# Second attention of a graph network: gathers and scatters in one phase, edge scores and places moved into it

### What is the reference?

```python
x_norm = layernorm(x, g1, be1)
q, k, v = (x_norm @ W + b for W, b in ((Wq, bq), (Wk, bk), (Wv, bv)))     # 8 heads of 16
scores = einsum('ehd,ehd->eh', q[src], k[tgt]) / sqrt(16)
scores = scores + (edge_attr_128 @ Wc + bc)                               # edge scores
p = exp(scores - segment_max(scores, tgt)[tgt])
probs = p / segment_sum(p, tgt)[tgt]
messages = (probs[:, :, None] * v[tgt]).reshape(E, 128)
out = zeros_like(x).at[src].add(messages) @ Wo + bo
x = x + out
x = x + relu(layernorm(x, g2, be2) @ W1 + b1) @ W2 + b2
```

### Which lines change?

The records' load, the copy of the counts and the stage of places and edge scores are gone from the second attention's path. The two phases of the attention become one:

- The messages' room is zeroed by 25 DMAs from ScalarE's queue in an early phase (`count_inversions`); only GpSimd waits for them, ahead of the first scatter.
- The weights of the second attention and the sources' indices are loaded during the norms (`beside`).
- Edge scores are worked out tile by tile on TensorE from the edge attributes, and VectorE adds them to the reduced products.
- Places by source are worked out in 25 chunks of 16 tiles: two ahead of the gathers, the others during the scatters.
- Message slots go from 8 to 6, and share the space of the gathers' ring.

```diff
 count_inversions:
+            @block.scalar
+            def _(act):
+                rows = g.messages.rearrange("(n p t) m -> n p t m", n=ZERO_PIECES, t=SRC_TILES)
+                for n in range(ZERO_PIECES):
+                    act.dma_start(rows[n], spread(g.zeros[:], 1, SRC_TILES)).then_inc(g.cleared, 16)
 ...
 attention, GpSimd, behind the gathers:
+                pool.wait_ge(g.cleared, 16 * ZERO_PIECES)
+                for m in range(QUADS):
+                    q = QUADS - 1 - m
+                    slot = m % MSG_SLOTS
+                    pool.wait_ge(placed, chunk_of(q) + 1)
+                    pool.wait_ge(weighed, m + 1)
+                    pool.wait_ge(named, m + 1)
+                    for t in tiles_of(q):
+                        nc.gpsimd.indirect_dma_start(
+                            out=g.messages, out_offset=bass.IndirectOffsetOnAxis(ap=g.pos[:, t:t + 1], axis=0),
+                            in_=sent[:, slot, t % QUAD, :], in_offset=None).then_inc(scattered[slot], 16)
 ...
 attention, TensorE:
+                def score_edges(n, q):
+                    pe.wait_ge(edges_in[n % EDGE_SLOTS], 16 * (n // EDGE_SLOTS + 1))
+                    wait(pe, summed, n - 1)
+                    for t in tiles_of(q):
+                        at = t % QUAD
+                        mm = t_.matmul(vals[n % 2][:, 0, at * HEADS1:(at + 1) * HEADS1], edges[:, n % EDGE_SLOTS, at * P:(at + 1) * P], g.wc[:],
+                                       start=True, stop=True)
+                    mm.then_inc(edged, 1)
+
+                def count_keys_above(c):
+                    first, n = key_chunk(c)
+                    to = near_rows[c % 2].rearrange("p t d -> p (t d)")[:, 0:n * BLOCKS]
+                    pe.wait_ge(keys_marked, c + 1)
+                    wait(pe, placed, c - 1)
+                    if c >= KEYS_FIRST:
+                        pe.wait_ge(scored, QUADS)
+                    t_.matmul(to, g.tri_bf[:], key_oh[:, 0:n * BLOCKS], start=True, stop=False)
+                    of = KEY_CHUNKS - 1 - c
+                    for a in range(2):
+                        mm = t_.matmul(to, g.ident_bf[0:KEY_CHUNKS, of:of + 1].to_broadcast([KEY_CHUNKS, P]),
+                                       base_parts[:, a, :, 0:n].rearrange("c g t -> c t g"), start=False, stop=(a == 1))
+                    mm.then_inc(counted, 1)
 ...
+                pe.wait_ge(summed, QUADS)
+                for m in range(QUADS):
+                    q, seq = QUADS - 1 - m, QUADS + m
+                    pe.wait_ge(oht_in[seq % SHEETS], 16 * (seq // SHEETS + 1))
+                    pe.wait_ge(divided, BLOCKS - FIRST[q * QUAD])
+                    wait(pe, weighed, m - 1)
+                    for j in range(4):
+                        if j < len(tiles_of(q)):
+                            expand(seq, q, tiles_of(q)[j], vals[m % 2], g.v_parts)
+                        side(SEND_FROM + 4 * m + j)
+                    for name, c in keys_at.get(m, ()):
+                        if name == "place_keys":
+                            count_keys_above(c)
 ...
 attention, VectorE:
                 def reduce(q):
...
-                    v.tensor_reduce(score[:, :, q * QUAD:q * QUAD + n, :].rearrange("p a t h -> p t a h"),
-                                    prod[:, place(q) % 2, 0:n].rearrange("p t (a h d) -> p t a h d", a=HALVES, h=HEADS0), X, ALU.add)\
+                    ch(v.tensor_reduce(reduced[:, half, 0:n], prod[:, half, 0:n].rearrange("p t (h d) -> p t h d", h=HEADS1), X, ALU.add))
+                    dve.wait_ge(edged, place(q) + 1)
+                    by_half = lambda ap: ap.rearrange("p t (a h) -> p a t h", a=HALVES)
+                    of_edges = vals[half][:, 0, 0:n * HEADS1].rearrange("p (t h) -> p t h", h=HEADS1)
+                    v.tensor_tensor(score[:, :, q * QUAD:q * QUAD + n, :], by_half(reduced[:, half, 0:n]), by_half(of_edges), ALU.add)\
                         .then_inc(summed, 1)
+                def keep_places(c):
+                    first, n = key_chunk(c)
+                    to = key_pos[:, 0:n * BLOCKS]
+                    dve.wait_ge(counted, c + 1)
+                    dve.wait_ge(keys_marked, c + 1)
+                    ch(v.tensor_tensor(to, near_rows[c % 2].rearrange("p t d -> p (t d)")[:, 0:n * BLOCKS], key_oh[:, 0:n * BLOCKS],
+                                       ALU.mult))
+                    ch(v.tensor_reduce(key_sum[:, 0:n], to.rearrange("p (t g) -> p t g", g=BLOCKS), X, ALU.add))
+                    v.tensor_copy(g.pos[:, first:first + n], key_sum[:, 0:n]).then_inc(placed, 1)
 ...
 window_attention:
+    mix_layers(nc, g, "mix", beside=[
+        (g.wqkv[:], g.ins["w_qkv"]), (g.src_idx[:], g.ins["edge_cols"][:, 0:TILES]), (g.wo[:], g.ins["w_o"]), (g.w1[:], g.ins["w_1"]),
+        (g.w2[:], g.ins["w_2"])])
     with nc.sbuf_tensor("q_parts_window1", [P, BLOCKS, 3, D], BF16) as g.q_parts:
-        with nc.sbuf_tensor("src_keys_w", [P, TILES], F32) as g.keys, nc.sbuf_tensor("before_w", [P, 1 + BLOCKS * TILES], F32) as before:
-            digits(nc, g, 0, "src_block_w", shift=7)
-            read_counts(nc, g, before)
-            place_keys(nc, g, BLOCKS, before, "place_w", positions=g.pos, edge_attributes=True, by_tile=True)
-        mix_layers(nc, g, "mix")
         plain_tables(nc, g, g.xa, whole_values=True)
-        with nc.sbuf_tensor("v_parts_w", [P, BLOCKS, 3, D], BF16) as g.v_parts, nc.sbuf_tensor("probs_w", [P, TILES, HEADS1], F32) as g.probs:
-            attention_scores(nc, g, g.w)
-            scatter_values(nc, g)
-        finish_blocks(nc, g, out)
+        with nc.sbuf_tensor("v_parts_w", [P, BLOCKS, 3, D], BF16) as g.v_parts, \
+                nc.sbuf_tensor("probs_w", [P, TILES, HEADS1], F32) as g.probs:
+            attention(nc, g, g.w)
+    finish_blocks(nc, g, out)
```

More of the change, by code:

```diff
@@ L346, in _ @@
                 ch(v.memset(g.ones[:], 1.0))
+                ch(v.memset(g.zeros[:], 0.0))
                 ch(v.tensor_copy(g.tri_bf[:], g.tri[:]))
@@ L441, in _ @@
                 sp.dma_start(g.counts, at[:, 0:BLOCKS * TILES]).then_inc(sent, 16)
-                sp.wait_ge(sent, 16)
+                sp.wait_ge(made, 1)
+                sp.dma_start(g.starts, first[:]).then_inc(sent, 16)
+                sp.wait_ge(sent, 32)
             @block.vector
@@ L446, in _ @@
                 v, ch = nc.vector, Chain(dve, made)
+                ch(v.tensor_copy(first[:], at[:, 0:BLOCKS * TILES:TILES]))
                 ch(v.tensor_tensor(many[:], at[:, TILES:1 + BLOCKS * TILES:TILES], at[:, 0:BLOCKS * TILES:TILES], ALU.subtract))
@@ L452, in _ @@
                 ch(v.tensor_copy(g.unordered[:], total[:, 0:1]))
[L455 to L474, removed]
 def digits(nc, g, word, name, and_with=None, shift=None):
@@ L897, in scalar, with norm_phase @@
             self.nc.scalar.activation(self.st[:, 4, :], self.st[:, 3, :], ACT.Sqrt).then_inc(self.std_ready, 1)
-def norm_phase(nc, g, name, work, norms, load=None):
+def norm_phase(nc, g, name, work, norms, load=None, beside=()):
     with Phase(nc, name) as p:
@@ L911, in _ @@
                     sp.dma_start(*load).then_inc(ln.loaded, 16)
+                    for to, of in beside:
+                        sp.dma_start(to, of).then_inc(ln.beside, 16)
+                    wait(sp, ln.beside, 16 * len(beside))
             @block.vector
@@ L2366, with key_chunk, chunk_of, key_stages @@
 HALVES = 2
-BIASES = 4
 SOFTEN1 = (("scores", 0), ("ends", 1), ("back", 2), ("raise", 3), ("probs", 4))
 SHEETS = 3
+EDGE_SLOTS = 3
 OH_LATE = 2
-MSG_SLOTS = 8
-LOADED_BLOCKS = 3
-CLOSE = (("take", 4), ("turn_sums", 5), ("project", 6), ("root", 7), ("normalise", 8), ("turn_normed", 9), ("open", 10), ("close", 12))
+MSG_SLOTS = 6
+KEY_TILES = 16
+KEY_CHUNKS = -(-TILES // KEY_TILES)
+KEYS_FIRST = 2
+KEYS_AHEAD = 6
+SEND_FROM = 4 * (QUADS + 1)
+def key_chunk(c):
+    first = (KEY_CHUNKS - 1 - c) * KEY_TILES
+    return first, min(first + KEY_TILES, TILES) - first
+def chunk_of(q):
+    return KEY_CHUNKS - 1 - q * QUAD // KEY_TILES
+def key_stages():
+    at = {}
+    for c in range(KEYS_FIRST, KEY_CHUNKS):
+        first, n = key_chunk(c)
+        m = place((first + n - 1) // QUAD)
+        at.setdefault(m - KEYS_AHEAD, []).append(("mark_keys", c))
+        at.setdefault(m - KEYS_AHEAD + 1, []).append(("place_keys", c))
+    return at
 def make_attention_plan():
@@ L2384, in make_attention_plan @@
     soften = adding = 0
+    divided_at = {}
     for k, grp in enumerate(GROUPS_OF):
@@ L2397, in make_attention_plan @@
                 put(adding, "divide", BLOCKS - 1 - b, 0)
-    order = lambda stage: stage[0] != "sum"
+                divided_at[b] = adding
     for k, i, _, q, _, _ in ITEM_LIST:
@@ L2402, in make_attention_plan, with attention @@
                 assert place(GROUPS_OF[k].lo // QUAD) <= place(later) + OH_LATE
-    return {u: sorted(stages, key=order) for u, stages in at.items()}
-def attention_scores(nc, g, w):
+    for q in range(QUADS):
```

(130 more changed lines are left out.)

158 lines of the change are left out of this document (44 added, 114 removed).

### What does the profiler show before the change?

How to read it: one execution, slowest core, us unless ns; L and a number is a source line. 1 busy time by engine, 2 the same in 40 slices (tenths; PEclk the granted TensorE clock), 3 DMA queues, 4 the chain that set the end, 5 groups by cost and what they waited for, 6 DMA issues and landing times. The chain is left out here.

```text
span 2985.4 us, 43711 instructions
## 1 busy us (share of the span) xinstructions
PE 1817.9 (61%) x14461; PEld 1499.5 (50%) x14462; DVE 1674.0 (56%) x4303; ACT 783.1 (26%) x1807; POOL 1532.2 (51%) x1569
## 2 busy tenths in 40 slices
PE   1297878888775778775458056666645443331587
PEld 0276767777674667664411035555544433320587
DVE  6654666777673677775455857777764111110464
ACT  2132565654431444331136000000000000000122
POOL 0002774655672777777200037777774777777100
PEclk9998899988885788787679565555656555555799
DMA  2034654555552565555267036665653333221443
GB/s 102 17 158 165 189 185 168 170 180 163 165 153 88 175 194 180 175 168 157 74 220 212 23 109 192 195 189 182 200 162 120 96 97 92 86 80 60 147 165 106
DMA packets 204230, 429.69 MB, mean 144 GB/s; under 512 B 41342, under 2 KB 122963, under 8 KB 200179
## 3 DMA queue, kind: packets, MB, share of 16 engines
q1 hardware_dynamic: 132900, 245.57, 24.6%
q0 software_dynamic: 62560, 154.65, 18.2%
q10 hardware_dynamic: 8560, 26.81, 2.3%
HBM read 291.50 MB, written 135.37 MB: 143 GB/s over the span
## 5 line engine op out<-in xcount | busy, mean ns | idle before, releaser
L1981 POOL DMA_INDIRECT stream_ring<-rel_tab,rel_idx x391 | 403.1, 1031 | 488.7 <-POOLq L279 273.9
L2461 POOL DMA_INDIRECT attend_ring<-q_tab,src_idx x391 | 370.4, 947 | 433.2 <-POOLq L279 314.4
L1981 POOL DMA_INDIRECT stream_ring<-next_tab,rel_idx x391 | 384.1, 982 | 169.5 <-issue 115.4
L2776 POOL DMA_INDIRECT messages<-spread_values_ring,pos x391 | 374.4, 957 | 148.1 <-issue 118.0
L2002 PE MATMUL stream_near_rows<-q_parts_window,stream_oht 128*128 128x128 bf16 x3294 | 327.2, 243 | 46.4 <-DVE layer_weights L2124 32.2
L2741 PE MATMUL spread_values_value_rows<-v_parts_w,spread_values_oht 128*128 128x128 bf16 x1647 | 175.0, 293 | 269.4 <-DVE spread_values_ring L2755 259.6
L2002 PEld LDWEIGHTS stream_near_rows<-q_parts_window,stream_oht 128*128 128x128 bf16 x3294 | 265.0, 111 | 77.8 <-issue 52.0
L2741 PEld LDWEIGHTS spread_values_value_rows<-v_parts_w,spread_values_oht 128*128 128x128 bf16 x1647 | 154.0, 135 | 290.2 <-issue 279.0
L2755 DVE TENSOR_TENSOR spread_values_ring<-spread_values_value_rows,probs_w 128x512 f32<-128x512 f32 (+1 forms) x98 | 67.7, 691 | 391.7 <-DMA messages<-spread_values_ring,pos 380.1
L2509 PE MATMUL attend_near_rows<-q_parts_window,attend_oht 128*128 128x128 bf16 x1647 | 200.1, 290 | 49.8 <-DVE layer_weights L2585 38.9
L2040 PE MATMUL stream_sums<-stream_ring,layer_weights 128*128 128x132 f32 x1152 | 198.6, 322 | 13.1 <-DVE stream_ring L2175 10.3
(11 more groups left out here) (340 smaller groups left out, 3784.8 us busy)
## 6 DMA issues: line engine op xcount, KB each, us to landing
messages<-layer_weights SPq DMA_DIRECT2D x51, 550.0 KB
finish_msgs<-messages SPq DMA_DIRECT2D x25, 1122.0 KB
place_w_ea<-edge_attr SPq DMA_DIRECT2D x56, 448.0 KB
rel_tab<-tab_tab SPq DMA_DIRECT2D x25, 768.0 KB
next_tab<-layer_weights ACTq DMA_DIRECT2D x25, 768.0 KB
stream_ring<-rel_tab,rel_idx POOLq DMA_INDIRECT x391
stream_ring<-next_tab,rel_idx POOLq DMA_INDIRECT x391
attend_ring<-q_tab,src_idx POOLq DMA_INDIRECT x391
```

The costliest lines, as they stand in the source:

```text
L1981: nc.gpsimd.indirect_dma_start(out=ring[:, at_ring(t), 0:2 * D], out_offset=None, in_=tab_in, in_offset=bass.IndirectOffsetOnAxis(ap=g.rel ...
L2461: nc.gpsimd.indirect_dma_start(out=ring[:, at_ring(t), :], out_offset=None, in_=g.q_tab, in_offset=bass.IndirectOffsetOnAxis(ap=g.src_idx[ ...
L2776: nc.gpsimd.indirect_dma_start(out=g.messages, out_offset=bass.IndirectOffsetOnAxis(ap=g.pos[:, t:t + 1], axis=0), in_=ring[:, slot, t % Q ...
```

### What were the times without the change?

| | us |
|---|---|
| median of 3 runs (2987.89 to 2989.09) | 2988.89 |
| the profiled execution, its own time | 2987.17 |
| its span in the trace | 2985.4 |
| TensorE matmul busy | 1817.9 (61%) |
| VectorE busy | 1674.0 (56%) |
| GpSimd busy | 1532.2 (51%) |
| ScalarE busy | 783.1 (26%) |
| spreading values: VectorE idle ahead of the weighing, for the scatters | 380.1 |

### What did the forecast say?

It took the serial stages ahead of the second attention as on the path, and GpSimd's stream as setting the attention's end. 2989 - 172 - 19 + 20 + 10 = 2828 us; predicted 2826 us, range 2785 to 2890.

### Did it help?

Slower: a run takes 0.75% more time than it did.

The changed kernel took 3011.49 us (median of 4 runs, 3008.24 to 3012.04), the kernel before 2988.39 us beside it: a ratio of 1.0075, 95% interval 1.0058 to 1.0093. It is slower by 0.75%, clear of the noise. The profiled execution has a span of 3010.3 us against 2985.4.

A forecast was written before the change was run, and what follows sets the result against it.

The forecast's parts named there:

- the allowance for the zeros: Early phase: zeroing 28.7 MB in short rows competes with the early loads, estimated at +10 us.
- The other reading: Early phase: ScalarE held until nearly all zeros are written, 199 us; gathers stretch 30 us; 3027 us; chance of slower 0.04.
- the hole: Second attention, last gather to first scatter: 29 us becomes about 10 us, so -19 us.
- VectorE's slack: Attention gathers: VectorE waited for gathered rows only 23 us in 350 us, a slack of 0.3 us a quad.
- allowed 20 us in the gathers: Second attention: gathers lose their hold in the denser parts, estimated at +20 us.
- The price: Attention edge scores on TensorE: 391 fp32 matmuls at 346 ns, 1.4 us a quad of 5.0 us.
- The stages taken out: Between second typed layer and second attention: 174 us deleted or hidden but for barriers, about -172 us.
- The places by source: Second attention: this work fits into VectorE's idle time during the scatters; no time added in the sum.
- 30 us of allowances: Two estimates in the sum: +20 us for the gathers and +10 us for the zeroing.

### Why was the prediction wrong?

**The main cause: zeroing at the start held ScalarE, and with it everybody.** The change moves 28.7 MB of zeros into an early phase, as 25 transfers from ScalarE's queue. It takes ScalarE from 22.5 to 160.3 us to issue them. The first issue takes 0.65 us, the median one 5.8 us, which is about the time that one transfer takes to be written (1.15 MB at the 196 GB/s of that stretch is 5.9 us): ScalarE issues at the pace of the writing. What limits how far ahead it can issue is not shown. The phase's closing barrier needs ScalarE, so all engines stand still, and the next stage starts at 161.4 instead of 27.9 us: 133.5 us lost. With the same transfers issued by SyncE during the typed layers, one at a time, that stage started at 29.5 us and the kernel took 2885.5 instead of 3011.5 us; the other stretches together were 6 us longer. With long rows at the old place, ScalarE was held for 44 us and the kernel took 2920.9 us.

**The step that failed first** was the allowance for the zeros, 10 us. It treated them as traffic that competes with the early loads, and put the time that ScalarE is held by issuing them at nothing. The 2885.5 us with the zeros moved lie inside the forecast's range, 2785 to 2890 us: this loss alone made the change slower instead of faster. The other reading, that ScalarE can't leave the phase until nearly all zeros are written, was in the prediction as the way to a slower kernel, priced at 199 us and 3027 us in all, but with a chance of only 4% for all that is slower. The result came by that way, but that 3027 is so near to 3011.5 us is luck: the hold was 133.5 and not 199 us, and from first gather to first scatter the loss was 51 us, where this reading had 11 (30 more in the gathers, 19 less in the hole). No row shown ahead of the forecast could tell the two readings apart, so the chance had nothing to rest on. The kernel before wrote the same bytes during the gathers, as 51 transfers from SyncE, with a median of 0.43 us for one issue.

**The second step that failed** was the attention. The forecast priced the edge scores at 1.4 us of new TensorE work a quad (four tiles of 128 edges), charged it against VectorE's slack and allowed 20 us in the gathers, and took 19 us off the hole ahead of the scatters.

The price took the mean of one record, 346 ns, for one matmul. But such an fp32 matmul shows as two records here, and so does that of the row the price came from: its 120 records belong to 60 matmuls, two for each of 30 softmax steps in that stretch, and are busy for 25.9 us together, 0.43 us for each matmul. Measured, the four matmuls of a quad take 1.85 us where the granted clock was 0.50. In a steady stretch of the gathers TensorE was busy for 214 of 350 us before, 3.1 us a quad (70 quads), and is busy for 349 of 400 us after, 5.0 us a quad (again 70). A quad of gathers lasted 5.0 us, so TensorE's work alone now fills the old step, before any of its waits for VectorE and ScalarE inside the softmax; a quad takes 5.7 us in that stretch. TensorE becomes the engine that the others wait for, and the gathers span 528 instead of 489 us.

The hole ahead of the scatters grew by 13 us instead of shrinking. The last product starts 28.5 us after the last gather (before: 8.8 us), since the quads in the ring that are already gathered have still to pass through TensorE. From there to the first weighing it takes another 13 us, in which VectorE works on the softmax of the last edges; the forecast's 10 us for the whole hole left this out. From first gather to first scatter all that is 51.4 us more, where the forecast had about 1 us more.

With one matmul a quad instead of four (three quarters of the edge scores left out), the stretch took 511.8 instead of 569.8 us, and the kernel 2959.4 us. The granted clock, 0.59 before and 0.52 after, was 0.59 again in that run. So the extra matmuls are shown as the cause, but not how much of the loss is their own time and how much the lower clock. The error was to look for slack on VectorE only: the engine that got the work had 39% of its time idle, and the work with the clock that went with it used up most of that.

**What was right, and what was luck.** The stages taken out were worth 169.5 us (forecast 172). Gathers and scatters, where nothing holds them, kept their step of about 1.25 us. The places by source, worked out during the scatters, cost nothing large: from first scatter to the end it is 5 us more, which wasn't taken apart, and neither were the 5 us more in the typed layers. With zeros moved and one matmul a quad the kernel took 2829.5 us, next to the forecast of 2826, but that is in part luck. The forecast held 30 us of allowances for losses that this run no longer had; without them its sum is 2798 us. Against that sum, this run gained 160 and not 172 us ahead of the first gather, 5 and not 19 us from first gather to first scatter, and lost 6.5 us from there to the end. The cause of the 12 and the 6.5 us stays open.

### What carries over to other kernels?

A transfer that nobody waits for can still stop the engine that issues it: when many are issued in a row, ask how long the issuer is held, and whether a barrier stands behind it. Spread such transfers over a phase with other work, one at a time, and give them long rows. When new work goes onto an engine that is 60% busy, price it in time per step of the loop against the step itself, count how many records one instruction makes before a record's mean is taken for its price, and look at who waits for that engine, not only at the engine that seems nearest to the limit.

### What did the runs show of the hardware that was not expected?

- Zeros in rows of 528 bytes were written at 196 GB/s with a DMA share of 1.23, so with the DMA engines fully busy; in rows of 8976 bytes, from a source of such rows, the same bytes went at 407 GB/s. The Trainium skill, "DMA: Bandwidth & Descriptors", section "Why small descriptors are slow (HBM only)", names a fixed overhead of each packet and of each descriptor as the reason for slow small transfers; these two runs agree in direction, and show that at 528 bytes half the rate is lost.
- Issuing such a transfer took 0.54 us on SyncE's queue when the zeros came one at a time, and 5.8 us (median) in a row of 25 on ScalarE's, of which the first took 0.65 us. With long rows it took 1.3 us (median, 4.5 at most), though a transfer then took longer to land, 23.5 against 18.5 us.
- An fp32 matmul with a full 128x128 weight load and only 8 columns shows as two records of 352 ns each (mean; they overlap). Four such matmuls took 1.85 us where the granted clock was 0.50, the lower of its two levels (1.2 GHz), and 1.04 us where it had risen to 0.86.
- TensorE's granted clock was 0.52 through the gathers while it was busy for 87% of the time. Before the change it was 0.59 at 61% busy, and with one matmul a quad it was 0.59 at 70%.
